# Moving the fp32 copy of an LSTM's h from VectorE to GpSimd

### What is the reference?

```python
xW = jnp.einsum('ntd,dg->ntg', x, Wx) + b
def step(carry, xw_t):
    prev_h, prev_c = carry
    a = xw_t + prev_h @ Wh
    i = jax.nn.sigmoid(a[:, :Hd])
    f = jax.nn.sigmoid(a[:, Hd:2 * Hd])
    o = jax.nn.sigmoid(a[:, 2 * Hd:3 * Hd])
    g = jnp.tanh(a[:, 3 * Hd:])
    next_c = f * prev_c + i * g
    next_h = o * jnp.tanh(next_c)
    return ((next_h, next_c), next_h)
(_, _), hs = jax.lax.scan(step, (h0, c0), jnp.swapaxes(xW, 0, 1))
x = x + jnp.swapaxes(hs, 0, 1)
```

### What was edited?

The multiplication that makes the whole h in fp32 is taken out of `new_h` on VectorE. GpSimd gets a loop of its own over the steps, two steps to a turn, in which it waits for `tanh_c` of a cut and makes the whole h of that cut. VectorE's high part signals a new semaphore, `s_h_high`, and the low part waits for it as well as for `s_h_made`, which GpSimd now signals.

```diff
--- before.py
+++ after.py
@@ -221,6 +221,7 @@
         s_products = sem("products_ready")
         s_cell = sem("cell_ready")
         s_tanh_c = sem("tanh_c_ready")
+        s_h_high = sem("h_high_ready")
         s_h_made = sem("h_made")
         s_h_kept = sem("h_kept")
         s_out_psum = sem("out_psum")
@@ -312,6 +313,14 @@
             nc.gpsimd.memset(x_scaled[:, :], 0.0).then_inc(s_x_in, 16)
             pool.wait_ge(s_consts, 3)
             nc.gpsimd.tensor_copy(ident16[:, :], ident[:, :]).then_inc(s_consts, 1)
+
+            with pool.Fori(0, T // 2) as pair:
+                for u, cut in itertools.product(range(2), range(C)):
+                    turn = pool.snap(pair * (2 * C) + (u * C + cut + 1))
+
+                    pool.wait_ge(s_tanh_c, turn)
+                    nc.gpsimd.tensor_tensor(h_now[u][:, cut:K:C, :], products[cut][:, 2 * GC:].rearrange("p (s b) -> p s b", b=N),
+                                            tanh_c[cut][:, :].rearrange("p (s b) -> p s b", b=N), ALU.mult).then_inc(s_h_made, 1)
 
 
         @block.tensor
@@ -789,12 +798,12 @@
                 tanh3 = tanh_c[cut][:, :].rearrange("p (s b) -> p s b", b=N)
 
                 dve.wait_ge(s_tanh_c, turn)
-                nc.vector.tensor_tensor(high, o3, tanh3, ALU.mult)
-                nc.vector.tensor_tensor(whole, o3, tanh3, ALU.mult).then_inc(s_h_made, 1)
+                nc.vector.tensor_tensor(high, o3, tanh3, ALU.mult).then_inc(s_h_high, 1)
 
             def split_h(cut, u, turn):
                 whole, high, low = h_views(cut, u)
 
+                dve.wait_ge(s_h_high, turn)
                 dve.wait_ge(s_h_made, turn)
                 nc.vector.tensor_tensor(low, whole, high, ALU.subtract).then_inc(s_h[cut], 1)
```

### What did one profiled run look like?

One profiled execution on the slowest core, in us unless ns is written; L12 is line 12 of the kernel. 1 busy time (PEld: TensorE's weight loads), 2 busy tenths in 40 slices (PEclk: granted clock), 3 DMA queues, 4 the chain that ended last, 5 costly groups with the idle time before them and its releaser, 6 DMA issues.

```text
span 2059.7 us, 157758 instructions
## 1 busy us (share of the span) xinstructions
PE 1451.7 (70%) x67598; PEld 1108.6 (54%) x67598; DVE 1388.7 (67%) x7779; ACT 943.7 (46%) x3846; POOL 1.2 (0%) x9
## 2 busy tenths in 40 slices
PE   1467777777777777777777777777777777777754
PEld 1245555555555555555555555555555555555554
DVE  7257777777777777766666766667666667676665
ACT  2234444445444445444444444444444444444443
POOL 0000000000000000000000000000000000000000
PEclk8699999999999999999999999999999999999999
DMA  7422323332333333323332222332232232232310
GB/s 264 51 34 35 49 43 48 44 41 41 47 45 47 45 47 46 45 33 46 44 44 44 37 38 37 41 41 36 37 41 36 37 46 36 34 43 37 42 21 11
DMA packets 79767, 94.48 MB, mean 46 GB/s; under 512 B 4760, under 2 KB 70296, under 8 KB 78496
## 3 DMA queue, kind: packets, MB, share of 16 engines
q1 hardware_dynamic: 79648, 93.36, 30.7%
HBM read 17.84 MB, written 8.39 MB: 13 GB/s over the span
## 4 chain that ended last, share of the span: by engine, by line
PE 48%; DVE 31%; issue 10%; ACT 7%; DMA 2%; SPq 1%; DVEq 1%; ACTq 0%
PE rec L350 47%; DVE turned L755 8%; ACT gates L526 7%; DVE summed L762 6%; DVE products L770 6%; DVE h_win L799 3%; DVE h_win L792 2%; DVE h_now L793 2%; DVE gates L778 2%; DMA seeds<-staged 1%; DMA x_rows<-in_x_dram 1%; SPq L274 1%; PE p_proj L337 0%; DVE most_parts L654 0%; DVEq L806 0%
## 5 line engine op out<-in xcount | busy, mean ns | idle before, releaser
L350 PE MATMUL rec<-wh_parts,h_win 128*32 128x128 f16 x65536 | 1024.2, 221 | 551.7 <-DVE h_win L799 510.7
L350 PEld LDWEIGHTS rec<-wh_parts,h_win 128*32 128x32 f16 x65536 | 948.1, 98 | 728.9 <-ACT rec L483 710.9
L755 DVE STREAM_TRANSPOSE turned<-rec 128x128 f32<-128x128 f32 x1024 | 324.8, 317 | 339.1 <-PE rec L350 248.1
L526 ACT ACTIVATE gates<-summed 128x64 f32<-128x64 f32 x1024 | 262.4, 256 | 584.9 <-DVE summed L762 584.9
L540 ACT ACTIVATE b_raw_then_rows<-h_win 128x64 f16 (+1 forms) x512 | 249.1, 487 | 317.6 <-DVE h_win L799 317.6
L770 DVE SCALAR_TENSOR_TENSOR products<-gates 128x48 f32<-128x48 f32 x1024 | 207.9, 203 | 123.7 <-ACT gates L526 120.9
L483 ACT ACTIVATE rec<-seeds 128x128 f32 (+1 forms) x1026 | 269.7, 263 | 37.1 <-DVE seeds L749 37.1
L532 ACT ACTIVATE tanh_c<-gates 128x16 f32<-128x16 f32 x1024 | 212.0, 207 | 131.8 <-DVE gates L778 131.8
L762 DVE TENSOR_TENSOR summed<-turned 128x64 f32<-128x64 f32 x1024 | 228.2, 223 | 23.3 <-issue 3.9
L792 DVE TENSOR_TENSOR h_win<-products,tanh_c 128x16 f16<-128x16 f32 x1024 | 176.0, 172 | 80.9 <-ACT tanh_c L532 80.9
L337 PE MATMUL p_proj<-wx_hi,xt_hi 128*128 (+1 forms) x496 | 194.9, 393 | 0.0
(11 more groups left out here) (113 smaller groups left out, 339.4 us busy)
## 6 DMA issues: line engine op xcount, KB each, us to landing
seeds<-staged SPq DMA_DIRECT2D x512, 128.0 KB
x_rows<-in_x_dram SPq DMA_DIRECT2D x32, 256.0 KB
out_dram<-b_raw_then_rows SPq DMA_DIRECT2D x32, 256.0 KB
seeds<-in_L_cond_Wx_dram SPq DMA_DIRECT2D x4, 1024.0 KB, 7.9
seeds<-in_L_cond_Wh_dram SPq DMA_DIRECT2D x4, 1024.0 KB, 19.7
b_raw_then_rows<-in_L_cond_b_dram SPq DMA_DIRECT2D x1, 1024.0 KB, 24.0
h_rows<-in_cond_dram SPq DMA_DIRECT2D x1, 16.0 KB
```

Of the source, the lines that this page charges most:

```text
L350: m = nc.tensor.matmul(to[j * ROWS:(j + 1) * ROWS, :].rearrange("p (g f) -> p g f", g=GATES), window(win, k, q), by_gate(w)[:, k, :, q * C ...
L526: nc.scalar.activation(gates[cut][:, 0:GATES * GC], summed[cut][:, :], ACT.Tanh, scale=unit_reg).then_inc(s_gates, 1)
L755: nc.vector.transpose(turned[u % 2][:, cut * GATES:(cut + 1) * GATES, :], rec[cut][:, 0:HALF].rearrange("p (g f) -> p g f", g=GATES)).then ...
```

### What were the times without the change?

| | before |
|---|---|
| time, median of 3 (lowest to highest) | 2073.05 us (2070.63 to 2073.16) |
| profiled execution, its time / its span | 2061.55 us / 2059.7 us |
| granted TensorE clock, mean | 0.976 |
| busy: TensorE matmul / VectorE / ScalarE / GpSimd | 1451.7 / 1388.7 / 943.7 / 1.2 us |
| chain that ended last: TensorE / VectorE / issue / ScalarE | 48% / 31% / 10% / 7% |
| whole h (L793) on VectorE | 1024 instructions, 172.3 us, mean 168 ns |
| whole h (L793) in the chain that ended last | 2% of the span |

### Faster or slower?

The kernel now needs 1.6% more time.

The changed kernel takes 2104.15 us (2103.33 to 2104.93), beside 2071.84 us for the kernel before on the same chip: ratio 1.0159, 95% interval 1.0141 to 1.0176. It is slower by 32 us, or 63 ns for each of the 512 steps.

The account below looks back on a forecast made before the run. The prediction took the serial chain to cut 0's low half of h as the bound in each of 512 steps; 0.05 us gained per step made 26 us off 2073, so 2047 us, between 2025 and 2095.

Parts of the forecast that it names:

- The forecast's other side: GpSimd's product in each step takes 0.35 us, each step loses about 0.09 us, about 2119 us; chance of slower 0.35.
- What bounds a step: In the time-step loop, TensorE's recurrent matmuls wait for cut 0's low part; cut 1's has slack behind the first 48 matmuls.
- Taking the whole h off VectorE frees 0.08 us a step: On VectorE, cut 0's low part needs the high part alone and could start at 1203.99, 0.08 us earlier.
- GpSimd starts 0.04 us after `tanh_c`: On GpSimd, the whole-h product can start about 0.04 us after tanh_c ends, at 1203.77.
- GpSimd's product takes some 0.21 us: On GpSimd, the product with two inputs of 16 columns was estimated at some 0.21 us, ending at 1203.98.
- The low part starts 0.04 us after GpSimd's product: On VectorE, the low part follows GpSimd's end at 1203.98 by a 0.04 us hand-over, starting at 1204.02.
- The rival: GpSimd's product takes 0.35 us through longer start or shared memory way; 0.09 us lost a step; chance of slower 0.35.

### Why was the prediction wrong?

The forecast was 2047 us, from 50 ns saved in each step; the kernel took 2104.15 us, and a usual step is 69 ns longer (3.719 us after 3.650). The forecast's other side, a GpSimd operation of 0.35 us, did not happen either.

**The main cause** is one wait instruction on VectorE. The low part of h (the fp16 rest that TensorE's next step waits for) now waits for two signals, and only one wait rides on the operation as a condition of its start. The other, for GpSimd's product, became an instruction of its own: it takes the signal 38 ns after the product ends, lasts 21 ns, and the low part starts 45 ns behind it, 104 ns in all where it was 34. Exchanging the two waits in the source, with all work left as changed, brought the time from 1.0159 of the kernel before to 0.9994 of it (2064.56 us, beside 2066.34 on the same chip); and adding the signal and the wait to the kernel before, without GpSimd, lengthened its usual step to 3.721 us, as the change did.

Step by step:

- *What bounds a step: TensorE cannot start before the low part of cut 0, while cut 1's has slack.* Right. TensorE still starts 0.15 us after that operation ends, and with only cut 1's product on GpSimd the usual step grew by 11 ns.
- *Taking the whole h off VectorE frees 0.08 us a step.* Right. With that product made by no engine, the usual step was 84 ns shorter than before.
- *GpSimd starts 0.04 us after `tanh_c`.* Too early: it starts 0.07 to 0.08 us after it. The 0.04 was read from a hand-over to VectorE.
- *GpSimd's product takes some 0.21 us.* Nearly right: 0.223 us on the mean of 1024, 0.226 for cut 0. The estimate was put together from a memset's start and a cast's reading time; the sum came near, and no run shows its two parts singly. With the later start, the product ends 0.30 us after `tanh_c`, the very place where VectorE's whole h ended. So of the predicted 50 ns nothing is left even with the waits exchanged (3.648 us a step): the product on GpSimd is no gain and no loss.
- *The low part starts 0.04 us after GpSimd's product, with "the same 0.04 us hand-over".* This is the step that failed. It took 0.104 us, since the hand-over was counted as one wait while the diff made it two. Of the 119 ns by which the usual step missed the forecast (69 lost, not 50 saved), this is 64, the later start of GpSimd 38 and its longer product 16 or so. The last two alone would have left the time as it was; the hand-over made it a loss, 69 ns x 512 = 35 us, beside 32 us measured.
- *The rival: GpSimd slowed to 0.35 us by a longer start or by sharing the way to the memory with VectorE's two-input operations.* The loss came, but not by this way: start and product together took 0.30 us, within the 0.30 that cost nothing. Work beside each other does slow VectorE, but hardly in the changed kernel: with GpSimd's product beside a whole h that VectorE made as well, the high part took 204 ns instead of 168 and the next operation came 42 ns later; in the changed kernel the high part takes 172 ns on the mean, as before, and the operation behind it 172 instead of 168 (171 too where no engine makes the product). The Trainium skill, GPSIMD Engine Reference, Specifications, says that GpSimd's interfaces to SBUF are shared with VectorE and that VectorE's instructions with two SBUF inputs contend; the 204 ns agree.

The size of the loss also has a small part that was not isolated: the long steps at the heads of the loop body add 6 us more than before in the profiled executions.

### What carries over to other kernels?

When a change moves one of two operands to another engine, count the waits of the consumer: the second one can become an instruction in front of it, and if the signal that comes last stands there, it costs 60 to 70 ns each time (here 512 times, some 35 us). Let the latest signal ride on the operation and the early one stand alone; in this build that is the order of two source lines. Compare kernels by the usual step as well as by the total: between kernels that differ by a few instructions in a step, the time that the heads of this loop body add went from 80 to 220 us, which hid the change of the usual step in the totals of most experiments.

### What did the runs show of the hardware?

- A wait that stands alone on VectorE took 21 ns, and the operation behind it started 45 ns after that: 104 ns from producer to consumer instead of 34, where it took the signal that came last. Where it took the earlier signal it cost nothing (0.9994 of the time before). The price was the same for a signal of GpSimd and one of VectorE itself. A second wait on an operation, and a signal counted by 2 on an operation that also waits, both made such instructions (on GpSimd of 17 ns). The Trainium skill, Perfetto Trace Analysis, Identifying Dependency Chains, says that instructions which wait on several engines may have event-semaphore instructions inserted ahead of them; the trace agrees, with 1024 of them on line 807 of the changed kernel. There were 1024 as well where both signals were VectorE's own.
- A `tensor_tensor` of 128x16 fp32 took GpSimd 223 ns and VectorE 168 ns; GpSimd started 0.07 to 0.08 us after ScalarE's end, VectorE 0.03 to 0.04.
- Behind the branch back of the loop VectorE could stand still for 2.81 us, with an instruction load of 8 KB in that time; TensorE, idle for 3.61 us, ran its next step at a granted clock of 0.56. The Trainium skill, Runtime: NRT & Kernel Launch, Instruction fetch mechanics, says that a taken branch to code outside the window held forces a fetch before execution goes on; the idle time behind the branch fits that, but no run here shows that a fetch is what ends it. Which layout of the code would avoid it was not tried.
